# Four rows of a partition side by side in every float32 matrix, and weight pieces of 64 partitions

## The edit

The host interleaves four rows of each partition instead of two. The kernel reads the matrices in that layout: a piece is now one half of the partitions (64) with four rows each, 16 KB runs in float32, 8 KB in bf16. In the first prelude (`rows=1`) each piece is still issued row by row, 4 KB at a time, now 64 partitions wide. Whole-matrix conversions read 16 KB runs over 128 partitions.

```diff
@@ convert(g, e, m, c0, cn)
-            g.dma_start(wb[e, m].rearrange("p (i n) -> p i n", n=2 * D)[:, c0 // 2:(c0 + cn) // 2, :],
-                        W[e].rearrange("(i p t) n -> p i (t n)", p=P, t=2)[:, c0 // 2:(c0 + cn) // 2, :]
-                        ).then_inc(*cvt[e].up("end", 16))
+            if cn == DC:
+                to = wb[e, m].rearrange("p (i n) -> p i n", n=4 * D)
+                of = W[e].rearrange("(i p t) n -> p i (t n)", p=P, t=4)
+            else:
+                i, h = c0 // 4, 64 * (c0 % 4 // 2)
+                to = wb[e, m].rearrange("p (i n) -> p i n", n=4 * D)[h:h + 64, i]
+                of = W[e].rearrange("(i p t) n -> p i (t n)", p=P, t=4)[h:h + 64, i]
+            g.dma_start(to, of).then_inc(*cvt[e].up("end", 16))
@@ issue_w
-        def issue_w(g, tag, src, parts=(0, 1, 2, 3), rows=2):
+        def issue_w(g, tag, src, parts=(0, 1, 2, 3), rows=4):
...
-                rows_of = src.rearrange("(i p t) n -> p i (t n)", p=P, t=2)[:, k]
-                for t in range(0, 2, rows):
-                    g.dma_start(to[:, D * (2 * k + t):D * (2 * k + t + rows)],
+                i, h = k // 2, 64 * (k % 2)
+                rows_of = src.rearrange("(i p t) n -> p i (t n)", p=P, t=4)[h:h + 64, i]
+                for t in range(0, 4, rows):
+                    g.dma_start(to[h:h + 64, D * (4 * i + t):D * (4 * i + t + rows)],
                                 rows_of[:, D * t:D * (t + rows)]).then_inc(*wl[slot[u]].up(u, 16))
@@ prelude
-                    issue_w(g, tag, W, rows=1 if load_x else 2)
+                    issue_w(g, tag, W, rows=1 if load_x else 4)
@@ host
-    def pairs(W):
+    def quads(W):
         W = np.asarray(W, f)
-        V = W.reshape(W.shape[:-2] + (DC // 2, 2, P, D))
+        V = W.reshape(W.shape[:-2] + (DC // 4, 4, P, D))
         return np.ascontiguousarray(np.swapaxes(V, -3, -2)).reshape(W.shape)
```

More of the change, by code:

```diff
@@ L1251, in _ @@
                             for m, W in ((2, eW1), (3, eW2)):
-                                g.dma_start(ring[:, m].rearrange("p (i t) n -> p i (t n)", t=2),
-                                            W[e].rearrange("(i p t) n -> p i (t n)", p=P, t=2)
+                                g.dma_start(ring[:, m].rearrange("p (i t) n -> p i (t n)", t=4),
+                                            W[e].rearrange("(i p t) n -> p i (t n)", p=P, t=4)
                                             ).then_inc(*fbw.up((ps, e), 16))
@@ L1912, in prep_inputs @@
     common = {
[L1913 to L1916, removed]
+        "WqT": quads(np.asarray(L0_attn_Wq, f).T),
+        "WkT": quads(np.asarray(L0_attn_Wk, f).T),
+        "WvT": quads(np.asarray(L0_attn_Wv, f).T),
+        "WoT": quads(np.asarray(L0_attn_Wo, f).T),
         "colb": np.ascontiguousarray(np.concatenate(
@@ L1922, in prep_inputs @@
         "rbias": np.asarray(L0_ffn_router_b, f),
-        "sW1": pairs(L0_ffn_sW1),
-        "sW2": pairs(L0_ffn_sW2),
+        "sW1": quads(L0_ffn_sW1),
+        "sW2": quads(L0_ffn_sW2),
         "sb2": np.asarray(L0_ffn_sb2, f).reshape(1, D),
-        "eW1": pairs(L0_ffn_eW1),
-        "eW2": pairs(L0_ffn_eW2),
+        "eW1": quads(L0_ffn_eW1),
+        "eW2": quads(L0_ffn_eW2),
         "eb1": np.ascontiguousarray(eb1.reshape(P, DC * NE)),
```

## What the kernel has to compute

```python
h = x + 0.5 * ffn(layer_norm(x))
h = h + attention(layer_norm(h))           # 16 heads of 64, each query sees 32 keys to either side
out = h + 0.5 * ffn(layer_norm(h))         # the same weights as in the first ffn
def ffn(z):                                # shared expert + the best 3 of 15 routed experts
    y = relu(z @ sW1 + sb1) @ sW2 + sb2    # every matrix is 1024 x 1024, float32
    for e in range(15):
        y += weight[:, e:e+1] * (relu(z @ eW1[e] + eb1[e]) @ eW2[e] + eb2[e])
    return y
```

## Baseline

| what | value |
|---|---|
| time, median of 3 runs (1952.9 to 2042.28) | 1966.8 us |
| profiled execution: time / span of its slowest core | 1973.55 / 1971.9 us |
| spans of the 8 cores | 1919.2 to 1971.9 us |
| TensorE busy (share of the span) | 1648.6 us (84%) |
| TensorE busy, granted clock, DMA share in 200:300 us (p1) | 98.83 us, 1.00, 1.03 |
| the same in 900:1000 us (attention) | 93.69 us, 0.97, 0.99 |
| the same in 1600:1700 us (p3) | 82.87 us, 0.95, 0.84 |
| DMA packets, bytes moved | 104254, 342.51 MB |

### One profiled run, no edit

How to read it: one execution, slowest core, us unless ns; L and a number is a source line. 1 busy time by engine, 2 the same in 40 slices (tenths; PEclk the granted TensorE clock), 3 DMA queues, 4 the chain that set the end, 5 groups by cost and what they waited for, 6 DMA issues and landing times. The chain is left out here.

```text
span 1971.9 us, 30589 instructions; the slowest of 8 cores (1919.2 to 1971.9 us)
## 1 busy us (share of the span) xinstructions
PE 1648.6 (84%) x10299; PEld 824.7 (42%) x10299; DVE 648.9 (33%) x1282; ACT 749.8 (38%) x1564; POOL 570.3 (29%) x596
## 2 busy tenths in 40 slices
PE   1687997999899953678999998778999999787887
PEld 0333443444344422344555554433344444343443
DVE  4173221222121224445555334365412121121221
ACT  2512332233223312256677677511233333232332
POOL 2102320232122213244443334001034345244332
PEclk9897999999999985898999998889999999898999
DMA  9996999999999989359997789995998879679763
GB/s 243 214 144 120 205 209 239 181 209 210 240 179 213 202 199 219 118 106 148 150 147 116 99 103 182 151 149 76 228 288 191 226 167 207 176 136 220 161 125 51
DMA packets 104254, 342.51 MB, mean 174 GB/s; under 512 B 21466, under 2 KB 21722, under 8 KB 99988
## 3 DMA queue, kind: packets, MB, share of 16 engines
q0 software_dynamic: 70176, 215.88, 66.9%
q1 hardware_dynamic: 31716, 115.74, 18.8%
q10 hardware_dynamic: 2192, 8.65, 1.4%
HBM read 411.11 MB, written 142.34 MB: 281 GB/s over the span
## 5 line engine op out<-in xcount | busy, mean ns | idle before, releaser
L579 PE MATMUL bk<-m,m 128*128 128x512 bf16 (+1 forms) x2112 | 439.1, 367 | 33.1 <-ACT m L733 17.3
L597 PE MATMUL bk<-m,m 128*128 128x512 bf16 x1888 | 437.2, 385 | 23.7 <-DVE m L1067 22.8
L579 PEld LDWEIGHTS bk<-m,m 128*128 128x128 bf16 x2112 | 196.7, 98 | 264.5 <-issue 49.1
L1160 POOL DMA_INDIRECT m<-zd,m x135 | 142.1, 1053 | 487.3 <-issue 217.5
L597 PEld LDWEIGHTS bk<-m,m 128*128 128x128 bf16 x1888 | 181.6, 99 | 229.5 <-issue 41.8
L733 ACT ACTIVATE m<-bk,m 128x512 bf16<-128x512 f32 (+1 forms) x264 | 172.0, 658 | 249.3 <-PE bk L579 243.9
L1070 DVE TENSOR_SCALAR m<-bk,m 128x512 f32<-128x512 f32 x150 | 109.4, 749 | 424.9 <-PE bk L597 416.7
L805 ACT COPY m<-bk 128x1024 bf16<-128x1024 bf16 x135 | 136.1, 1010 | 139.4 <-PE bk L707 133.6
L1067 DVE COPY m<-bk 128x512 f32<-128x512 f32 x120 | 83.0, 692 | 286.7 <-DMA Yd<-m 210.3
L353 POOL DMA_DIRECT2D m<-eW x152 | 84.6, 577 | 308.6 <-PE bk L579 161.2
L1803 POOL TENSOR_TENSOR m<-m,m 128x768 bf16<-128x768 bf16 x64 | 106.4, 1663 | 208.6 <-DVE m L1780 208.6
(11 more groups left out here) (162 smaller groups left out, 1533.2 us busy)
## 6 DMA issues: line engine op xcount, KB each, us to landing
m<-eW POOLq DMA_DIRECT2D x136, 512.0 KB
m<-wb SPq DMA_DIRECT2D x30, 2048.0 KB, 14.4
wb<-eW POOLq DMA_DIRECT2D x72, 512.0 KB, 10.3
Yd<-m SPq DMA_DIRECT2D x120, 256.0 KB
wb<-eW POOLq DMA_DIRECT2D x6, 2048.0 KB, 47.3
m<-x ACTq DMA_DIRECT2D x4, 2048.0 KB, 22.5
zd<-m SPq DMA_DIRECT2D x32, 256.0 KB, 14.6
out<-m SPq DMA_DIRECT2D x16, 512.0 KB
```

The source lines that it names most:

```text
L579: mm = pe.matmul(bank[2 + n % 2][:, 0:w], wt[:, c, dh * P:(dh + 1) * P], XT[:, c, 0:w] if subs[i][2] == 4 else XT5[:, c, :], start=(c == 0 ...
L597: mm = pe.matmul(ybank[q % 3], H[:, c, b * P:b * P + P], wt[:, c, 512 * n:512 * n + 512], start=(c == 0), stop=(c == DC - 1))
L1160: g.indirect_dma_start(xrow[h], None, zd, bass.IndirectOffsetOnAxis(ap=idx[:, b0 + b:b0 + b + 1], axis=0), bounds_check=last_row, oob_is_e ...
```

## A guess before measuring

TensorE was taken to bound the kernel where most weights arrive, and a chain of waits through five gathers the last third. The sum 1966.8 - 7 + 3 gave about 1962 us, put at 1961, range 1938 to 1992 us.

## Timing with the edit

The edit cost 1.1% of the run time.

Over 22 runs each the changed kernel takes 1992.05 us by the median (1973.53 to 2135.59) and the kernel before 1971.83 us. The ratio is 1.0106 with a 95% interval of 1.0079 to 1.0133, which leaves disturbed runs out: the change makes the kernel 1.1% slower, some 21 us. The profiled execution took 1984.8 us, against 1973.55 before.

What follows compares the result with a forecast made beforehand.

Steps and rivals of the forecast that it cites:

- A faster weight read buys nothing in the first expert stage.: First expert stage, 200 to 300 us: TensorE busy 98.8 of 100 us, DMA engines' share 1.03, so no gain there.
- Fewer packets save 3.5% of the queue's time.: GpSimd queue: 16,000 of 70,176 packets go, saving 47 us of the queue's 1,319 us.
- a quarter of a packet's 187 ns is fixed: Assumed fixed part of a hardware-queue packet's time, 47 ns for each packet saved; no profile row splits it.
- The gathers of the second layer get 3 to 7 us shorter.: Last third: five gathers, 95.8 us together, gain 3 us, perhaps 7 with what the weights' earlier landing frees elsewhere.
- The prelude, where the first weights are issued in more pieces, costs 2 to 3 us more.: First prelude: 32 added issues, 18 us on GpSimd, mostly hidden behind the loads of x; 2 to 3 us charged.
- The rival to the prediction: Pieces on 64 partitions drain at half rate; gathers take 48 us longer, 2012 us; slower by over 2% had 0.11.
- the likeliest case: Whole kernel: changed time within 2% of the time before, given a chance of 0.80.

## Review

### Why the prediction was wrong

**The main cause.** The change makes the float32 runs of the direct weight pieces 16 KB long. The stores of the first expert layer's results, 2 KB a packet on the SyncE queue, share the DMA engines with them. While a store was open and weights moved, 33.9 store packets a microsecond went beside 34.2 weight packets before, and 22.2 beside 17.7 of the long ones after, so a store moved a third slower. With two result buffers VectorE's copies wait for those stores, and TensorE for the copies: 35.1 us instead of 19.9. The first expert layer took 558.5 us instead of 537.8. With the pieces alone put back to 8 KB runs on 128 partitions it took 537.4 us and the kernel as long as before (1.000). That long packets are the cause is shown by this and by three more shapes of the pieces. That they act through turns rests on the packet rates: with the stores of the kernel before cut into 1 KB rows at the same bytes the layer took 576.1 us, but with stores of half as many packets the changed kernel won nothing back (559.1 us).

**"A faster weight read buys nothing in the first expert stage."** This is the step that failed. It is right that nothing was gained there, but from TensorE being 98.8% busy in one window with the DMA engines full, the prediction took the stage as neutral and gave it no term in the sum. It lost 20.7 us. The row that warned was in the page of the profile before: VectorE's copy idle 210.3 us behind `Yd<-m`. With the engines full, the stores paid for a change in the weights' packets. The layer grew by 20.7 us with 15.2 us of waits; the rest is matmuls that ran longer, at a lower clock. Behind one of 3.27 us eight matmuls took 3.18 us instead of 1.89 at a granted clock of 0.56, and TensorE's busy time in the layer rose from 516.0 to 521.9 us.

**Fewer packets save 3.5% of the queue's time.** The size was near: 15,360 packets went, and the queue's engine time fell by 4.4%. That a quarter of a packet's 187 ns is fixed was an assumption, and no run shows the split. In the first layer the GpSimd queue's engine time fell by 4.1% (6,977 to 6,690 us a core), and a weight packet of twice the bytes took 791 ns against 410, so the saving was there and bought nothing. What a conversion piece of attention took to land fell from 10.3 to 8.3 us.

**The gathers of the second layer get 3 to 7 us shorter.** They did not: 100.3 us on the chain against 95.8, and the second layer took 515.9 us against 513.9. With the pieces back at 8 KB runs it took 517.0 us, so no gain and no loss in it can be put down to the pieces.

**The prelude, where the first weights are issued in more pieces, costs 2 to 3 us more.** The other way: the first expert matmul came at 172.7 us instead of 176.3, as a mean over the cores of one execution each, although GpSimd issued 32 weight pieces instead of 16 up to the second matrix. With the old pattern of issues put back it came at 177.6 us. Why more pieces were quicker is open.

**The rival to the prediction: 64 partitions drain at half the rate and the gathers take half as long again, 2012 us.** The direction was right and the mechanism was not. (With those 48 us the prediction's own sum of 1966.8 - 7 + 3 gives 2011.) Pieces of 64 partitions with short packets cost nothing that can be measured (1.0023, 0.998 to 1.0067), and long packets on all 128 partitions cost 1.46% (1.0077 to 1.0216). The Trainium skill, "SBUF — State Buffer", section "Door 1: The DMA port swizzle", measures 196 GB/s on 64 partitions against 328 on 128. At the 0.14 MB a microsecond that the cast writes here this limit did not show.

**Time, range and chances.** 1961 us was the forecast, with a range of 1938 to 1992, and 1992.05 us was measured; a gain was forecast and a loss came. The sum, 1962.8 us, started from 1966.8 us for the kernel before, which took 1971.83 over the later runs: 5 us of the distance are that. The change is inside 2%, as the likeliest case had it, but that was luck: neither the gain in the gathers nor the neutral first layer came.

The Trainium skill, "DMA: Bandwidth & Descriptors", section "Queues, rings and completion order", states that each engine takes turns between the queues it has work for, a whole packet at a time. A packet there is typically 9 to 17 descriptors, while the trace counts single runs, so the 33.9 against 34.2 a microsecond agree if the packets of both queues hold as many. The 1 KB rows, at 55.0 against 35.6, show that this does not hold for every length. Read as a mechanism of this kernel ahead of time, that rule with the row of the stores would have pointed at the right wait.

### What to carry to other kernels

Before lengthening the runs of a bulk transfer, look for the small, latency-bound transfers that share its DMA engines from another queue, and count packets: here the stores of an expert are 1,024 packets of 2 KB, and beside 1,024 weight packets, at 34 a microsecond, they already filled 30 of the 36 us of an expert. What matters is not the queue's own time (it fell by 4.4%) but whether someone waits for the other queue with only two buffers. A busy TensorE says that nothing is waited for now, not that a stage can take slower neighbours.

### What the runs showed of the hardware that had not been expected

- Between two DMA queues with work the shares went by packet more than by byte: 33.9 store packets of 2 KB a microsecond beside 34.2 weight packets that write 4 KB, and, with 16 KB runs on 128 partitions, 16.5 of 2 KB beside 17.5 that write 8 KB. It was not always one for one: 22.2 beside 17.7 with 16 KB runs on 64 partitions, and 55.0 beside 35.6 with store rows of 1 KB.
- Doubling a casting packet from 8 to 16 KB read brought 3.5% in the first layer: 410 ns became 791 ns.
- Pieces of 64 partitions with 16 KB runs let more stores through than pieces of 128: the layer took 558.5 us with them, and 574.5 us with the others on the six cores with a granted clock of 0.95 or more in it.
- The mean time to land of the first layer's stores did not rise (12.5 us before, 11.7 after, 960 stores each); its spread did: the slowest tenth took over 19.7 us instead of 15.6. Many short stalls came in place of a few: 18 a core instead of 9.
